# First layers of the dense stages: zero-padded 128-row weights against products on their own 32 or 64 rows

### What does this kernel compute?

```python
def gcn(h, W, b):
    m = (h @ W)[src] * norm[:, None]
    return segment_sum(m, dst, N) + b
h_nuc  = elu(gcn(X[:, :32], W_nuc,  b_nuc))     # W_nuc:  32 x 128
h_surf = elu(gcn(X[:, 32:], W_surf, b_surf))    # W_surf: 32 x 128
g = softmax(gcn(concatenate([h_nuc, h_surf], axis=1), W_fuse, b_fuse), axis=1)
x = layernorm(x + g)
# message MLP, WM1: 64 x 128, WM2: 128 x 128, WM3: 128 x 64
y = relu(relu(x[src] @ WM1 + bM1) @ WM2 + bM2) @ WM3 + bM3
z = segment_sum(y, dst, N)
# update MLP, WU1: 128 x 128
u = relu(relu(concatenate([x, z]) @ WU1 + bU1) @ WU2 + bU2) @ WU3 + bU3
x = layernorm(x + u)
```

### Which lines change?

Each first-layer product reads the rows that have weights, and only those: 32 rows in `gcn_dense` (four products a unit, one for each 32-row tile of the array), 64 rows in `mlp("_m")` (two products a unit, one for each 64-row tile). Each writes an accumulator bank of its own, as before. The semaphore `hidden` becomes two, one for each half m, and is raised by both products of the half; all four products of a unit wait for both linear steps of the unit before. In the message MLP both products raise `one`, so its waits count two a unit.

```diff
--- before.py
+++ after.py
@@ -1522,7 +1522,8 @@
                         for c in range(2)]
                 agg, agg_t, neg, lin = zip(*bufs)
                 padded = sem("padded")
-                scaled, turned, copied, hidden = sem("d_scaled"), sem("d_turned"), sem("d_copied"), sem("d_hidden")
+                scaled, turned, copied = sem("d_scaled"), sem("d_turned"), sem("d_copied")
+                hidden = [sem(f"d_hidden{m}") for m in range(2)]
                 neg_made, exp_made, lin_made = sem("neg_made"), sem("exp_made"), sem("lin_made")
                 elu_made, fused, out_made = sem("elu_made"), sem("fused"), sem("fused_out")
 
@@ -1585,12 +1586,14 @@
 
                         def hide(u, c):
                             pe.wait_ge(copied, u + 1)
+                            wait_past(pe, lin_made, 2 * u)
                             for m in range(2):
-                                wait_past(pe, lin_made, 2 * u - 1 + m)
                                 for h, n in enumerate((EVEN, UB - EVEN)):
-                                    mm = nc.tensor.matmul(ps_h[:, m, h, 0:n * P], w_gcn[:, h, m * H:(m + 1) * H],
-                                                          agg_t[c][:, 0:n * P], start=True, stop=True)
-                                mm.then_inc(hidden, 1)
+
+                                    own = slice(F * h + F // 2 * m, F * h + F // 2 * m + F // 2)
+                                    nc.tensor.matmul(ps_h[:, m, h, 0:n * P], w_gcn[own, h, m * H:(m + 1) * H],
+                                                     agg_t[c][own, 0:n * P], start=True, stop=True) \
+                                        .then_inc(hidden[m], 1)
 
                         def fuse(u, c):
                             pe.wait_ge(elu_made, 2 * u + 2)
@@ -1608,13 +1611,14 @@
                     def _(act):
                         def copy(u, c):
                             act.wait_ge(turned, u + 1)
-                            wait_past(act, hidden, 2 * u - 2)
+                            for m in range(2):
+                                wait_past(act, hidden[m], 2 * u - 2)
                             nc.scalar.activation(agg_t[c], ps_t[:, c, :], ACT.Copy).then_inc(copied, 1)
 
                         def linear(u, c):
                             wait_past(act, elu_made, 2 * u - 2)
                             for m in range(2):
-                                act.wait_ge(hidden, 2 * u + m + 1)
+                                act.wait_ge(hidden[m], 2 * u + 2)
                                 nc.scalar.activation(
                                     lin[c][:, m, :], ps_h[:, m, :, :].rearrange("p a b -> p (a b)")[:, 0:UN],
                                     ACT.Identity, bias=b_gcn[:, m:m + 1]).then_inc(lin_made, 1)
@@ -1634,6 +1638,7 @@
                     nc.psum_tensor("ps_2" + tag, [P, 2, 512], F32) as ps_2, \
                     nc.psum_tensor("ps_3" + tag, [P, 512], F32) as ps_3:
                 slots, cols = (UB, UN) if last else (2 * EVEN, EVEN * P)
+                ones_a_unit = 1 if last else 2
                 bufs = [share((P, slots, width), (P, cols), (P, UN), (P, UN), (P, UB, F), (P, 4, UB),
                               start=NB * DP + c * MLP_BYTES) for c in range(2)]
                 into, into_t, hid_1, hid_2, res, sums = zip(*bufs)
@@ -1647,11 +1652,12 @@
                         mm = nc.tensor.matmul(ps[:, c, 0:up - lo], w[:, :], src[:, lo:up], start=True, stop=True)
                     return mm
 
-                def stacked_layer(ps, w, src):
+                def stacked_layer(ps, w, src, done):
 
                     for h, n in enumerate((EVEN, UB - EVEN)):
-                        mm = nc.tensor.matmul(ps[:, h, 0:n * P], w[:, h, :], src[:, 0:n * P], start=True, stop=True)
-                    return mm
+                        own = slice(F * h, F * h + F)
+                        nc.tensor.matmul(ps[:, h, 0:n * P], w[own, h, :], src[own, 0:n * P], start=True,
+                                         stop=True).then_inc(done, 1)
 
                 def at(k):
                     return P * k if last else place(k)
@@ -1700,7 +1706,10 @@
                         def first(u, c):
                             pe.wait_ge(copied, u + 1)
                             wait_past(pe, one_act, u)
-                            (layer if last else stacked_layer)(ps_1, w1, into_t[c]).then_inc(one, 1)
+                            if last:
+                                layer(ps_1, w1, into_t[c]).then_inc(one, 1)
+                            else:
+                                stacked_layer(ps_1, w1, into_t[c], one)
 
                         def second(u, c):
                             pe.wait_ge(one_act, u + 1)
@@ -1723,11 +1732,11 @@
                     def _(act):
                         def copy(u, c):
                             act.wait_ge(turned, u + 1)
-                            wait_past(act, one, u - 1)
+                            wait_past(act, one, ones_a_unit * (u - 1))
                             nc.scalar.activation(into_t[c], whole(ps_t, cols), ACT.Copy).then_inc(copied, 1)
 
                         def relu(u, c):
-                            act.wait_ge(one, u + 1)
+                            act.wait_ge(one, ones_a_unit * (u + 1))
                             wait_past(act, two, u - 1)
                             nc.scalar.activation(hid_1[c], whole(ps_1), ACT.Relu,
                                                  bias=b_hid[:, hb:hb + 1]).then_inc(one_act, 1)
```

### Where does the old version spend its time?

How to read it: one execution, slowest core, us unless ns; L and a number is a source line. 1 busy time by engine, 2 the same in 40 slices (tenths; PEclk the granted TensorE clock), 3 DMA queues, 4 the chain that set the end, 5 groups by cost and what they waited for, 6 DMA issues and landing times. The chain is left out here.

```text
span 2215.7 us, 42908 instructions
## 1 busy us (share of the span) xinstructions
PE 1913.4 (86%) x17527; PEld 1683.7 (76%) x17527; DVE 1260.2 (57%) x2340; ACT 951.7 (43%) x1936; POOL 1244.8 (56%) x1007
## 2 busy tenths in 40 slices
PE   0005999999999999898899999995988999999997
PEld 0004888888888888776799889894677999999965
DVE  6988999999999998464233543435530010101048
ACT  5736999999999999563000000001320000000043
POOL 3214888778878778110476666662106666666610
PEclk9999999999999999997999999997989999999998
DMA  3303554555454544203787778770057877778502
GB/s 104 104 1 137 200 202 192 198 197 196 190 194 188 193 187 188 119 0 149 293 307 307 282 285 308 266 308 10 0 237 267 305 307 296 286 301 304 207 15 46
DMA packets 70775, 436.29 MB, mean 197 GB/s; under 512 B 32195, under 2 KB 36280, under 8 KB 55480
## 3 DMA queue, kind: packets, MB, share of 16 engines
q1 hardware_dynamic: 35992, 387.08, 44.3%
q0 software_dynamic: 31568, 36.89, 6.3%
q10 hardware_dynamic: 3024, 9.64, 1.1%
HBM read 292.25 MB, written 141.28 MB: 196 GB/s over the span
## 5 line engine op out<-in xcount | busy, mean ns | idle before, releaser
L908 POOL DMA_INDIRECT rows<-table_dram,row_idx x924 | 1169.3, 1265 | 577.2 <-issue 239.7
L1309 PE MATMUL ps_sum<-region,HL 128*128 128x256 fp8e4 x7840 | 902.0, 274 | 5.0 <-DVE HL L794 5.0
L1309 PEld LDWEIGHTS ps_sum<-region,HL 128*128 128x128 f16 x7840 | 766.0, 99 | 94.0 <-DVE HL L794 5.2
L1161 ACT ACTIVATE region<-ps_cnt 128x392 uint16<-128x392 f32 x1280 | 615.3, 515 | 66.8 <-PE ps_cnt L1199 55.0
L1178 PE MATMUL ps_out<-region,HL 128*128 128x256 fp8e4 x3920 | 640.9, 272 | 1.4 <-ACT sums_t L1115 1.4
L1199 PE MATMUL ps_cnt<-hot_k,hot_l 128*128 128x196 bf16 x2560 | 574.0, 250 | 51.4 <-DVE hot_k L1061 51.4
L1178 PEld LDWEIGHTS ps_out<-region,HL 128*128 128x128 f16 x3920 | 364.0, 98 | 30.0 <-issue 1.9
L1336 ACT ACTIVATE sums_t<-ps_sum 128x256 f32<-128x256 f32 x80 | 30.6, 382 | 787.1 <-PE ps_sum L1309 742.8
L916 DVE TENSOR_TENSOR hot_g<-rel,iota_k 128x512 f16<-128x512 f16 x231 | 96.9, 422 | 443.8 <-PE ps_g L946 442.4
L1199 PEld LDWEIGHTS ps_cnt<-hot_k,hot_l 128*128 128x128 bf16 x2560 | 253.9, 100 | 80.9 <-ACT region L1161 49.7
L1061 DVE TENSOR_TENSOR hot_k<-hot_b,weight 128x1600 bf16<-128x1600 bf16 x320 | 301.3, 981 | 0.0
(11 more groups left out here) (201 smaller groups left out, 1407.7 us busy)
## 6 DMA issues: line engine op xcount, KB each, us to landing
region<-counts_dram SPq DMA_DIRECT2D x78, 3136.0 KB
counts_dram<-region SPq DMA_DIRECT2D x40, 3136.0 KB, 10.7
rows<-table_dram,row_idx POOLq DMA_INDIRECT x924
table_dram<-HL ACTq DMA_DIRECT2D x21, 448.0 KB, 15.2
out_dram<-X SPq DMA_DIRECT2D x13, 224.0 KB
region<-row_first_in SPq DMA_DIRECT2D x1, 832.0 KB, 4.9
region<-edge_rows_in,row_of POOLq DMA_INDIRECT x25, 3.7
region<-edge_rows_in SPq DMA_DIRECT2D x1, 309.0 KB
```

The costliest lines, as they stand in the source:

```text
L908: nc.gpsimd.indirect_dma_start(out=rows[:, TB * k + i, :], out_offset=None, in_=self.table, in_offset=bass.IndirectOffsetOnAxis(ap=row_idx ...
L1161: nc.scalar.activation(duo_out(buffer(j), d), duo_in(d), ACT.Copy).then_inc(evicted, 1)
L1309: mm = nc.tensor.matmul(ps_sum[:, t % 2, 0:DP], HL[:, h, :], counts8[t % 3][:, h, :], start=h == 0, stop=h == NB - 1)
```

### How fast was the old version?

| what | value |
|---|---|
| median of three runs | 2219.96 us |
| the profiled execution, its own time | 2217.56 us |
| its span | 2215.7 us |
| TensorE (PE) busy | 1913.4 us, 86% |
| VectorE (DVE) busy | 1260.2 us, 57% |
| GpSimd (POOL) busy | 1244.8 us, 56% |
| ScalarE (ACT) busy | 951.7 us, 43% |
| `gcn_dense` first-layer products, L1591, starts 926.4 to 1010.5 us | 29.6 + 22.9 us busy |
| `mlp("_m")` first-layer products, L1653, starts 1552.6 to 1618.2 us | 15.2 + 12.0 us busy |

### Did it help?

About level: a run takes 0.46% less time than it did.

The median went from 2220.53 us (2218.79 to 2223.91, 7 runs) to 2209.48 us (2203.88 to 2218.55, 7 runs). The ratio is 0.9954, with a 95% interval of 0.9938 to 0.9969: 10 us faster by the ratio, 11 by the medians. 2209.48 us lies inside the forecast range, but the gain is half of the 20 us that was forecast. The runs also lie farther apart: 14.7 us between the shortest and the longest, against 5.1 us before. That alone is weak evidence, as 23 later runs of the kernel before spread over 12.1 us. The longer runs have the lower mean granted clock of TensorE: 0.971 in the one of 2203.88 us, 0.962 in the one of 2218.55 us.

The account below looks back on a forecast made before the run. The prediction took TensorE to bound the first dense stage. 17 us there and 3 us in the message layers summed to 20 us, giving 2200 us, with a range of 2187 to 2215 us (faster 0.84, the same 0.1, slower 0.06).

Parts of the forecast that it names:

- the term of 17 us for the first dense stage: First dense stage: a unit goes from 6.52 to about 5.3 us, which over 14 units is 17 us.
- no rival in it: Passes don't overlap and tile switches cost some 0.4 us a unit in both stages: 2231 us; complete overlap: 2189 us.
- the overlap: First dense stage's first layer: four products cost about five pass lengths of 0.42 us instead of eight, gaining 1.3 us a unit.
- the next limit: First dense stage: the loop between ScalarE and VectorE, 5.02 us in sum, limits a unit next.
- the later waits for both linear steps: Later waits for both linear parts, which come 1 us before they are needed, should be free.
- switching tile sizes: Going into and out of small tiles without preloaded weights: 0.2 us a unit; in the message layers, half of 0.42 us.
- the message layers bring 3 us: Message layers' first layer: three pass lengths instead of four, 0.42 us less, half lost to switches; 3 us over 14 units.

### Why half of the forecast gain came

**The main cause.** Half of the gain was lost because TensorE's granted clock was at 0.50 (1.2 GHz of 2.4) for a good part of the first dense stage. In the profiled run of 2218.55 us it was 0.50 from 938 to 974 us, where it had been 1.00 before. Four units took 9.03 us each instead of the 5.13 us of full clock, 15.6 us in all; against the 6.52 us of the kernel before they lost 10.0 us, and the seven units behind them (973.02 to 1009.48 us, 5.2 us each) no more than won that back. With f16 products that nobody reads put into TensorE's two gaps of the fill (the stage's first units) the clock was at 1.00 from 932 to 996 us. The kernel then took 2200.51 us against 2221.93 us for the kernel before beside it (ratio 0.9905). The change as it is took 2209.48 us against 2220.53 us (0.9954). Filling the one gap of the kernel before brought nothing (2221.39 us against 2222.61), so the 9 to 11 us are the clock's. Of the 19.0 us between the profiled executions with and without the filling, 16.2 us lie in this stage. The run with the 36 us at half clock was the costliest of seven; what the others lost is read from their times only.

**Failed: the term of 17 us for the first dense stage took the clock of before, 1.00, for the clock after.** With the change in this stage alone the kernel took 2214.32 us against 2221.93 us, a ratio of 0.9962, so the stage brought 8 us and not 17. The forecast read 1.00 in a full stretch of the old kernel and carried it over to all 14 units; no rival in it had a lower clock. It never looked at the fill. ScalarE paces the fill, so a shorter first layer there becomes idle time: the gap ahead of unit 2 grew from 1.79 to 3.66 us. In the profiled run the clock dipped at the entry of the stage, came back, and fell behind this gap. With padded products and half of them left out (no row tile in the stage) the gap was 3.20 us and the clock fell behind it as well, so the tiles as such aren't needed for the fall. But a gap isn't the whole story. With the change in this stage alone the clock was at 0.50 from the entry up to 964 us, and with ten unused products put in only at unit 4 it was at 0.50 from the entry to 947 us, in both traces ahead of any of the two gaps. The old kernel's clock dipped at the entry too. Its first padded products ran for 4.25 us without a break, and it was at 0.93 in the mean of 928 to 932 us and 1.00 behind that; the small products ran for 2.08 us. Whether that is why it doesn't always come back after the change isn't shown. The Trainium skill, "TensorE: Matmul & The Clock Gate", Part 1, says that the clock takes one of two levels by how busy the engine has lately been; the traces here agree as to the levels, with 0.50 and 1.00 as the only ones of long stretches.

**Right in direction, wrong in size: the overlap.** The forecast let the second pass of a product queue behind its first, so that eight passes would cost as much as five. Eight passes of 3.17 us took 1.13 us, and the layer that follows them started 1.06 us after their start instead of 3.01. Its own sum was also off: a gain of 1.3 less 0.2 us a unit gives 5.4 us a unit and 15 us over 14 units, not 5.3 and 17. And the first units, which ScalarE paces, gained next to nothing. That the kernel with its gaps filled came to 2200.51 us, beside a forecast of 2200, is therefore in part luck: the larger overlap made up for these. Two 64-row tiles took 1.12 us instead of 1.67. That different row tiles can work side by side, up to four times faster for 32 rows, is what the Trainium skill says in "TensorEngine Tiling (Array Packing)", under Theoretical Speedup and Key Properties; here it was 2.8 times (3.17/1.13) and 1.5 times (1.67/1.12).

**Right: the next limit.** The forecast gave 5.3 us a unit at full clock with a floor of 5.0 us by the loop of ScalarE and VectorE; it took 5.13 us, though TensorE's part was shorter than reckoned. TensorE idles 0.72 of 14 us there, and VectorE and ScalarE have risen from 9 to 11.9 and 11.3 us busy.

**Wrong, but small: the later waits for both linear steps are not free.** The forecast put them at nothing. Once TensorE is faster they bind: it waits 0.46 and 0.62 us for ScalarE's linear step ahead of the products of some units, and behind the wait of 0.62 us VectorE waits 0.29 us for TensorE. No run took the old waits back, so what they cost in all isn't shown.

**Right: switching tile sizes costs little.** Ahead of the third layer the weight load stands 0.75 us, where it used to be done beside the products. Products and switch together take 989.96 - 988.90 = 1.06 us from start to start. The rest of TensorE's unit grew by 0.2 us, the forecast's estimate: from the start of the third layer to the transposes 3.18 us instead of 3.07, from there to the products 0.54 instead of 0.44. The Trainium skill, "TensorEngine Tiling (Array Packing)", Key Properties, has it that a change of tile mode empties the array; the weight load that starts only with the next layer's product agrees.

**Right: the message layers bring 3 us.** Alone they gave 2218.26 us against 2221.93 us, a ratio of 0.9988 (0.9977 to 0.9999): a unit fell from 4.96 to 4.71 us, and the fill lost a little, at a mean clock of 0.50 from 1555 to 1560 us instead of 0.84.

**Not shown.** What makes the clock fall at the entry in some runs and come back in others, and what ends the half-clock stretch. It ended after 12 us in the trace without tiles, and after about 20, 36 and 38 us in three traces with them; a burst of dense products put in later came only when the clock was already back.

### What carries over to other kernels?

Taking work off TensorE can cost it its clock, as it did here (0.50 for 36 us where it had been 1.00). Look at the fill of the pipeline, where another engine sets the pace, and ask how long TensorE will stand still there once it is faster. Where the longer runs of a kernel have the lower mean granted clock, look for a stretch at half clock in the trace. Here 21 dense products without use, in time that was idle, doubled the gain from 10 to 21 us. Products on 32 or 64 rows, each in its own row tile and bank, are worth it where TensorE bounds the stage, up to the loop of the other engines (here 5.1 us a unit).

### What did the runs show that was not expected?

- Products on different row tiles overlap more than reckoned: eight passes on four tiles took 1.13 us at full clock and 2.08 us at half clock, against 3.17 us for the eight padded ones at full clock.
- TensorE counted as busy without a gap for 36 us (36.00 of 36 us) at granted clock 0.50. A busy share of 100% in the profile didn't bring the clock back: 28 passes of 64 columns took 6.24 us of each 9.03 us there.
- The same small products and 64-column passes ran at 1.00 for 64 us, once the clock was up (932 to 996 us, with the gaps filled).
- The clock can dip at the entry of a stage and come back in one run and stay down for 20 to 38 us in another, with the same products ahead of it.
